# One-hot matrices of a dense graph: four edge chunks per Vector instruction, through a two-slot ring

## The chip, the cores and the metric

The kernel runs on one core of one Trainium2 chip. The metric is the device time of one execution in microseconds (us), median of the runs. Engines: TensorE (PE in the profile; PEld is its weight load), VectorE (DVE), ScalarE (ACT), GpSimd (POOL) and SyncE (SP). A name with a q (PEldq, DVEq, ACTq, POOLq) is the sequencer of that engine: register arithmetic, semaphore waits, branches.

## The reference, cut to what matters

Two layers of graph network and feed-forward work on 1250 nodes with 768 features. Both graph networks use the same 41250 edges, sorted by destination. The kernel turns them into two dense 1250 x 1250 matrices, once, near its beginning:

```python
MT[s, d] = sum of edge_weight[e] over the edges e with src[e] == s and dst[e] == d
CT[s, d] = number of edges e with src[e] == s and dst[e] == d
```

Everything behind that (low-rank adapter, GCN, mixture of experts, two attention layers over the graph, expert attention) is the same in both kernels.

## The kernel before, in words

`dense_graph` makes both matrices. The edges lie in `edge` as 330 chunks of 125 edges, a chunk across the partitions, with five numbers for each edge: source within its tile of 125 nodes (0 to 124), key (tile of the source times 1250, plus destination), and the weight in three bf16 parts whose sum is the fp32 weight. The destinations are cut into 50 windows of 25 nodes. For a window only the chunks that touch it are visited, `GR` = 4 chunks in a trip; the first and last chunk of each window are data (`lim_i`), so the loops have bounds in registers. In all there are 100 trips for the 50 windows, two for a window on the average.

For each chunk the engines make five bf16 matrices in SBUF: `A[:, g, 3]` (125 x 128, one-hot of the source), `A[:, g, 0..2]` (the same, times each weight part) and `G[:, g]` (125 x 250, one-hot of the key within the window). TensorE multiplies each of the four A by G and adds into one PSUM bank: four matmuls of 250 columns for a chunk, 16 for a trip (L426). Three go into the left half of the bank (MT), the fourth into the right (CT). ScalarE copies the finished bank into MT and CT (L463).

The work is shared so: DVE makes `A3` (L368), `G` (L370) and, for three chunks of four, `A0` (L373); ScalarE makes `A1`, every second `A2` and one `A0` by scaling `A3` (L455, seven instructions a trip); GpSimd makes the other `A2` (L290, two a trip). [...] `A` and `G` have four slots, one for each chunk of a trip, so every matmul and every one-hot instruction has a constant address. The hand-over is by chunk: `used` counts the chunks that TensorE is done with, `hot_one`, `hot_dve`, `hot_act` and `hot_pool` those that the makers have done. There is one order on each engine, written in the loops.

Of the kernel before, what the change touches and what calls it, by code (L numbers as in the profile page):

```python
# [13 lines left out]
BF16 = mybir.dt.bfloat16  # L14
# [189 lines left out]
def dense_graph(nc, low, cst, XT, MT, CT, ps):  # L204
# [3 lines left out]
    BY_ACT = 2  # L208
    with ExitStack() as c:
# [3 lines left out]
        def sem(name):  # L213
# [12 lines left out]
        act_edges, pool_edges = sb("act_edges", [EPC, GR, 5]), sb("pool_edges", [EPC, GR, 5])  # L226
# [14 lines left out]
        A = sb("A", [EPC, GR, 4, 128], BF16)  # L241
        G = sb("G", [EPC, GR, T * WIN], BF16)
# [4 lines left out]
        hot_one, hot_dve, hot_act, hot_pool, used, win_done, win_out = (  # L247
            sem("hot_one"), sem("hot_dve"), sem("hot_act"), sem("hot_pool"), sem("used"), sem("win_done"), sem("win_out"))
        copied, copied_act, copied_pool = sem("copied"), sem("copied_act"), sem("copied_pool")
# [13 lines left out]
        def count(eng, r):  # L263

            return eng.snap(r, min_val=0, max_val=NWIN * (NC_E + GR))

        @block.gpsimd
        def _(pool):
# [10 lines left out]
            pool.sem_inc(hot_pool, 1)  # L279
            begun = counter(pool, "begun_pool")  # L280
            with pool.Fori(0, NWIN) as w:
                first, end = limits(pool, w)
                with pool.Fori(first, end, GR) as ch:
                    at = count(pool, begun)
                    pool.wait_ge(hot_pool, at + 1)
# [6 lines left out]
                    pool.reg_add(begun, begun, GR)  # L292

        @block.vector
        def _(dve):
# [37 lines left out]
            nc.vector.memset(edge[:, NC_E:, :], -1.0)  # L333
            for i in range(2):
                nc.vector.tensor_copy(edge[:, 0:NC_E, i], ps[:EPC, i, 0:NC_E])
            link(nc.vector.tensor_copy(wrest[:], ps[:EPC, 2, 0:NC_E]))
            link(nc.vector.tensor_copy(wb[:], wrest[:]))
            link(nc.vector.tensor_copy(edge[:, 0:NC_E, 2], wb[:]))
            link(nc.vector.tensor_tensor(wrest[:], wrest[:], edge[:, 0:NC_E, 2], ALU.subtract))
            link(nc.vector.tensor_copy(wb[:], wrest[:]))  # L340
            link(nc.vector.tensor_copy(edge[:, 0:NC_E, 3], wb[:]))
            link(nc.vector.tensor_tensor(edge[:, 0:NC_E, 4], wrest[:], edge[:, 0:NC_E, 3], ALU.subtract))
# [12 lines left out]
            dve.sem_inc(hot_dve, 1)  # L355
            begun = counter(dve, "begun_dve")
            with dve.Fori(0, NWIN) as w:
                first, end = limits(dve, w)
                with dve.Fori(first, end, GR) as ch:
                    at = count(dve, begun)  # L360
                    dve.wait_ge(hot_dve, at + 1)
                    nc.vector.tensor_copy(mine[:], edge[:, bass.ds(ch, GR), :])
                    nc.vector.tensor_scalar(key[:], edge[:, bass.ds(ch, GR), 1], win_start[:, bass.ds(w, 1)], None,
                                            ALU.subtract).then_inc(copied, GR)
                    dve.wait_ge(copied, at + GR)
                    for g in range(GR):
                        dve.wait_ge(used, at + (g + 1))
                        nc.vector.tensor_scalar(A[:, g, 3, :], lo_iota[:], mine[:, g, 0:1], None,  # L368
                                                ALU.is_equal).then_inc(hot_one, 1)
                        last = nc.vector.tensor_scalar(G[:, g, :], key_iota[:].rearrange("p a w -> p (a w)"), key[:, g:g + 1],  # L370
                                                       None, ALU.is_equal)
                        if g != BY_ACT:
                            last = nc.vector.tensor_scalar(A[:, g, 0, :], lo_iota[:], mine[:, g, 0:1], mine[:, g, 2:3],  # L373
                                                           ALU.is_equal, ALU.mult)
                        last.then_inc(hot_dve, 1)
                    dve.reg_add(begun, begun, GR)

        @block.tensor
        def _(pe):
# [28 lines left out]
            pe.sem_inc(used, GR)  # L408
            begun = counter(pe, "begun_pe")
            with pe.Fori(0, NWIN // 2) as w2:  # L410
                for half in range(2):
# [4 lines left out]
                    nc.tensor.matmul(sums, zero_b[:, 0:128], zero_b[:], start=True, stop=False)  # L416
                    with pe.Fori(first, end, GR):
                        at = count(pe, begun)
                        for g in range(GR):
                            pe.wait_ge(hot_dve, at + (g + 2))  # L420
                            pe.wait_ge(hot_act, at + (g + 2))
                            if g % 2 == 0:
                                pe.wait_ge(hot_pool, at + (g + 3))
                            for i in range(4):
                                off = 256 * (i == 3)
                                last = nc.tensor.matmul(sums[:, off:off + T * WIN], A[:, g, i, :], G[:, g, :],  # L426
                                                        start=False, stop=False, skip_group_check=True)
                            last.then_inc(used, 1)
                        pe.reg_add(begun, begun, GR)
                    nc.tensor.matmul(sums, zero_b[:, 0:128], zero_b[:], start=False, stop=True).then_inc(win_done, 1)  # L430

        @block.scalar
        def _(act):
# [11 lines left out]
            def second_parts(w):  # L445
                first, end = limits(act, w)
                with act.Fori(first, end, GR) as ch:
                    at = count(act, begun)
                    act.wait_ge(hot_act, at + 1)
                    nc.scalar.activation(act_edges[:, :, 2:5], edge[:, bass.ds(ch, GR), 2:5], ACT.Copy).then_inc(copied_act, GR)  # L450
                    act.wait_ge(copied_act, at + GR)
                    for g in range(GR):
                        act.wait_ge(hot_one, at + (g + 1))
# [3 lines left out]
                        last.then_inc(hot_act, 1)  # L457
                    act.reg_add(begun, begun, GR)
# [9 lines left out]
            second_parts(0)  # L468
            with act.Fori(0, NWIN // 2 - 1) as w2:
                for half in range(2):  # L470
                    second_parts(w2 * 2 + half + 1)
                    copy_out(w2 * 2 + half, 5 + half)
            second_parts(NWIN - 1)
# [1748 lines left out]
```

## Time and profile before

| | us |
|---|---|
| median of 3 runs | 1988.19 (1984.78 to 1989.66) |
| the profiled execution | 1989.95 |
| its span | 1988.7 |
| the window loops of `dense_graph`, in the span | 66 to 363 |

The span is the profiled part of one execution. "Busy" counts engine instructions; sequencer instructions are listed by line apart, with minimum, median and maximum duration and the start of the first and the last.

### The profile page before, as it was taken

How to read it: one execution, taken by the hardware profiler on the slowest of the kernel's cores; microseconds unless marked ns; L12 is line 12 of the kernel's file. 1: busy time of each engine (PE TensorE's matmuls, PEld its weight loads, DVE VectorE, ACT ScalarE, POOL GpSimd, SP SyncE). 2: the span in 40 equal slices, each digit the busy share in tenths (PEclk: the TensorE clock that was granted, in tenths of full speed). 3: DMA queues.
4: the chain of work that ended last, by engine and by line, in shares of the span. 5: the costliest groups of instructions: out<-in, count | busy, mean ns of one | idle time of the engine just before them, and what ended most of it. 6: DMA issues, size and time to landing. Idle time of an engine off the chain costs nothing. (4 is left out here: it accounts for less than half of the span.)

```text
span 1988.7 us, 28918 instructions
## 1 busy us (share of the span) xinstructions
PE 1618.6 (81%) x8953; PEld 1209.9 (61%) x8954; DVE 1137.0 (57%) x2754; ACT 626.3 (31%) x1580; POOL 378.8 (19%) x441
## 2 busy tenths in 40 slices
PE   3788888989946999099258888799995999999997
PEld 2444444576546666055157778355553889888886
DVE  4888888731374212559989999434115455245254
ACT  1599999200020000041035555312002222122122
POOL 0466666500020002400000000300001810310300
PEclk9899999789955989599669999899997999999998
DMA  2000000100071685213002210110001100100111
GB/s 90 0 0 0 0 0 0 42 0 1 2 263 53 240 328 214 82 40 77 38 5 48 51 51 2 68 26 0 1 0 49 41 25 1 48 17 1 33 36 44
DMA packets 76782, 100.17 MB, mean 50 GB/s; under 512 B 33159, under 2 KB 57860, under 8 KB 75572
## 3 DMA queue, kind: packets, MB, share of 16 engines
q1 hardware_dynamic: 72536, 88.85, 14.0%
q0 software_dynamic: 2880, 7.00, 1.1%
q10 hardware_dynamic: 1280, 3.15, 0.4%
q8 instruction: 59, 0.97, 0.2%
q14 instruction: 27, 0.21, 0.0%
HBM read 87.97 MB, written 11.01 MB: 50 GB/s over the span
## 5 line engine op out<-in xcount | busy, mean ns | idle before, releaser
L1319 PE MATMUL ps<-B,gat_room 125*125 125x97 f32 x1600 | 199.1, 282 | 88.9 <-DVE gat_room L1279 88.9
L1319 PEld LDWEIGHTS ps<-B,gat_room 125*125 125x125 f32 x1600 | 186.6, 194 | 101.8 <-DVE gat_room L1279 99.4
L426 PE MATMUL ps<-g_G,g_A 125*128 125x250 bf16 x1600 | 212.2, 271 | 26.2 <-ACT g_A L455 9.6
L455 ACT ACTIVATE g_A<-g_A,g_act_edges 125x128 bf16<-125x128 bf16 x700 | 224.0, 391 | 10.0 <-DVE g_A L368 2.9
L426 PEld LDWEIGHTS ps<-g_G,g_A 125*128 125x128 bf16 x1600 | 132.6, 97 | 106.8 <-issue 54.3
L290 POOL TENSOR_SCALAR g_A<-g_lo_iota,g_pool_edges 125x128 bf16<-125x128 int16 x200 | 169.7, 851 | 71.4 <-PE ps L426 64.0
L1274 ACT ACTIVATE gat_room<-gat_room,g_scol 125x1250 f32<-125x1250 f32 x80 | 106.9, 1338 | 106.0 <-DVE gat_room L1268 106.0
L1084 DVE CUSTOM_DVE_ANT_0 g_junk<-g_srow,MN 125x1250 bf16<-125x1250 f32 x90 | 131.5, 1461 | 9.4 <-DMA g_srow<-ald 6.6
L1268 DVE SCALAR_TENSOR_TENSOR gat_room<-g_ab,g_scol 125x1250 f32<-125x1250 f32 x80 | 120.8, 1511 | 5.2 <-PE ps L1319 4.4
L1279 DVE SCALAR_TENSOR_TENSOR gat_room<-gat_room,CT 125x1250 f32<-125x1250 f32 x80 | 116.4, 1456 | 1.4 <-ACT gat_room L1274 1.3
L1660 POOL CAST a_wh<-a_raw 128x768 fp32r<-128x768 f32 x24 | 21.2, 882 | 496.4 <-PE ps L1690 250.0
L370 DVE TENSOR_SCALAR g_G<-g_key_iota,g_key 125x250 bf16<-125x250 int16 x400 | 114.9, 287 | 0.0
L368 DVE TENSOR_SCALAR g_A<-g_lo_iota,g_mine 125x128 bf16<-125x128 int16 x400 | 101.4, 254 | 4.8 <-PE ps L426 1.0
L373 DVE TENSOR_SCALAR g_A<-g_lo_iota,g_mine 125x128 bf16<-125x128 int16 x300 | 94.9, 316 | 0.0
L919 PEld LDWEIGHTS ps<-A,wi 128*128 128x128 f32 x576 | 76.0, 218 | 9.9 <-DMA wi<-in_L_ffn_wi_dram 4.7
L919 PE MATMUL ps<-A,wi 128*128 128x64 f32 x576 | 77.3, 303 | 5.2 <-DMA wi<-in_L_ffn_wi_dram 4.6
L981 DVE COPY A<-ps 64x384 f32<-64x384 f32 x32 | 17.5, 549 | 111.8 <-PE ps L931 111.8
L1261 PE MATMUL ps<-gat_room,B 128*125 128x384 f32 x240 | 79.4, 494 | 0.0
L1688 PE MATMUL ps<-xh,a_wh 128*128 128x500 f32 (+1 forms) x216 | 77.9, 361 | 1.1 <-DVE a_qkl L2058 1.1
L1170 POOL MEMSET A<- 125x10 f32 x1 | 0.1, 116 | 411.9 <-POOLq L1472 411.9
L1261 PE MATMUL ps<-gat_room,A 128*125 128x384 f32 x240 | 77.7, 486 | 0.0
L1689 PE MATMUL ps<-xl,a_wh 128*128 128x500 f32 (+1 forms) x216 | 77.5, 359 | 0.0
(339 smaller groups left out, 3262.6 us busy)
## 6 DMA issues: line engine op xcount, KB each, us to landing
wi<-in_L_ffn_wi_dram SPq DMA_DIRECT2D x16, 1152.0 KB, 9.0
wo<-in_L_ffn_wo_dram SPq DMA_DIRECT2D x16, 1152.0 KB, 11.7
g_ab<-abd SPq DMA_DIRECT2D x9, 1220.7 KB
gat_room<-in_L_gnn_W_dram SPq DMA_DIRECT2D x6, 1152.0 KB, 12.0
g_srow<-ald SPq DMA_DIRECT2D x9, 610.4 KB
a_raw<-in_L_ffn_Wqk_dram SPq DMA_DIRECT2D x12, 384.0 KB, 3.9
X<-in_x_dram SPq DMA_DIRECT2D x5, 750.0 KB
normd<-XN SPq DMA_DIRECT2D x5, 750.0 KB
```

The lines of the kernel that those rows point to most:

```text
L290: nc.gpsimd.tensor_scalar(A[:, g, 2, :], lo_iota[:], pool_edges[:, g, 0:1], pool_edges[:, g, 4:5], ALU.is_equal, ALU.mult).then_inc(hot_po ...
L368: nc.vector.tensor_scalar(A[:, g, 3, :], lo_iota[:], mine[:, g, 0:1], None, ALU.is_equal).then_inc(hot_one, 1)
L370: last = nc.vector.tensor_scalar(G[:, g, :], key_iota[:].rearrange("p a w -> p (a w)"), key[:, g:g + 1], None, ALU.is_equal)
L426: last = nc.tensor.matmul(sums[:, off:off + T * WIN], A[:, g, i, :], G[:, g, :], start=False, stop=False, skip_group_check=True)
L455: last = nc.scalar.activation(A[:, g, part, :], A[:, g, 3, :], ACT.Copy, scale=act_edges[:, g, part + 2:part + 3])
L919: last = nc.tensor.matmul(ps[:, 2 + i, f * CAP:(f + 1) * CAP], wi[:, e % RING, k, f * 128:(f + 1) * 128], xgT[:, q % 2, k, i * CAP:(i + 1) ...
L1084: nc.vector.tensor_tensor_reduce(out=rows["junk"][:], in0=rows["srow"][:, h % SRING, :], in1=MN[:, t, :], scale=1.0, scalar=-BIG, op0=ALU. ...
L1261: last = nc.tensor.matmul(ps[:NT, 4 + i % 4, 0:HALF], XT[:, k, t * NT:(t + 1) * NT], w[:, k, h * HALF:(h + 1) * HALF], start=(k == 0), sto ...
L1268: nc.vector.scalar_tensor_tensor(dst, rows["ab"][:, h % 2, 0, :], rows["scol"][:, 0, s, h:h + 1], rows["ab"][:, h % 2, 1, :], ALU.add, ALU ...
L1274: nc.scalar.activation(P, P, ACT.Exp, bias=rows["scol"][:, 1, s, h:h + 1]).then_inc(x_done, 1)
L1279: nc.vector.scalar_tensor_tensor(P, P, 2.0, ct, ALU.min, ALU.mult).then_inc(p_done, 1)
L1319: last = nc.tensor.matmul(ps[:NT, bank, at:at + C + 1], P[:, i % PR, t * NT:(t + 1) * NT], hx[:, s, h, :], start=(s == 0 and t % GO == 0), ...
```

## The change

`A` and `G` become a ring of `RING_G` = 2 slots, each of which holds a whole trip (four chunks), with the part ahead of the chunk, so that one instruction writes a contiguous stretch. DVE makes each kind of matrix for all four chunks by one `tensor_tensor`: `A3` (512 elements a partition), `G` (1000), `A0` and `A1` (512 each, `A3` times the weight part). ScalarE makes only `A2`, four instructions a trip. GpSimd makes no matrices; it fetches the trip's numbers from `edge` into `mine` (bf16) and `key` (int16) with two copies, and writes every number twice, so that all operands of DVE have an innermost pair of 2-byte elements with step 1. The key is no longer reduced by the window's start; DVE adds 25 to `key_iota` behind each window instead, between two waits. All semaphores count trips. `edge` is stored by kind. Which of the two slots is meant is in a register (`at % RING_G`), so the addresses of the matrices are now worked out in the loops, for DVE, ScalarE, GpSimd and TensorE. The closing matmul of a window has 2 columns instead of 512.

```diff
-    BY_ACT = 2
+    RING_G = 2
-        edge = sb("edge", [EPC, NC_E + GR, 5])
+        edge = sb("edge", [EPC, 5, NC_E + GR])
-        mine = sb("mine", [EPC, GR, 5])
-        key = sb("key", [EPC, GR])
+        mine = sb("mine", [EPC, RING_G, 3, GR, 2], BF16)
+        key = sb("key", [EPC, RING_G, GR, 2], I16)
-        A = sb("A", [EPC, GR, 4, 128], BF16)
-        G = sb("G", [EPC, GR, T * WIN], BF16)
+        A = sb("A", [EPC, RING_G, 4, GR, 128], BF16)
+        G = sb("G", [EPC, RING_G, GR, T * WIN], BF16)
...
+        def ring_slot(eng, at):
+            return bass.ds(eng.snap(at % RING_G, min_val=0, max_val=RING_G - 1), 1)
+        def hot_part(slot, part):
+            return A[:, slot, part, :, :].rearrange("p a g n -> p (a g) n")
+        def hot_key(slot):
+            return G[:, slot, :, :].rearrange("p a g n -> p (a g) n")
+        def in_pairs(x, m):
+            return x.rearrange("p g (m two) -> p g m two", two=2) if m is None else x.unsqueeze(2).broadcast_to([EPC, GR, m, 2])
+        def for_each_chunk(x, m):
+            return x.rearrange("p (m two) -> p m two", two=2).unsqueeze(1).broadcast_to([EPC, GR, m, 2])
...
(GpSimd, in the trip loop)
-                    nc.gpsimd.tensor_copy(pool_edges[:], edge[:, bass.ds(ch, GR), :]).then_inc(copied_pool, GR)
-                    pool.wait_ge(copied_pool, at + GR)
-                    for g in range(0, GR, 2):
-                        pool.wait_ge(used, at + (g + 1))
-                        nc.gpsimd.tensor_scalar(A[:, g, 2, :], lo_iota[:], pool_edges[:, g, 0:1], pool_edges[:, g, 4:5],
-                                                ALU.is_equal, ALU.mult).then_inc(hot_pool, 2)
+                    slot = ring_slot(pool, at)
+                    pool.wait_ge(hot_dve, at + 1)
+                    nc.gpsimd.tensor_copy(mine[:, slot, :, :, :].rearrange("p a i g t -> p (a i) g t"),
+                                          edge[:, 0:3, bass.ds(ch, GR)].unsqueeze(3).broadcast_to([EPC, 3, GR, 2])).then_inc(copied, 1)
+                    nc.gpsimd.tensor_copy(key[:, slot, :, :].rearrange("p a g t -> p (a g) t"),
+                                          edge[:, 4, bass.ds(ch, GR)].unsqueeze(2).broadcast_to([EPC, GR, 2])).then_inc(copied, 1)
...
(DVE, in the trip loop; the five lines of L362 to L374 go)
+                    dve.wait_ge(copied, at * 2 + 2)
+                    dve.wait_ge(used, at + 1)
+                    one = in_pairs(hot_part(slot, 3), None)
+                    nc.vector.tensor_tensor(one, for_each_chunk(lo_iota[:], 64), in_pairs(my[:, 0], 64),
+                                            ALU.is_equal).then_inc(hot_one, 1)
+                    nc.vector.tensor_tensor(in_pairs(hot_key(slot), None),
+                                            for_each_chunk(key_iota[:].rearrange("p a w -> p (a w)"), T * WIN // 2),
+                                            in_pairs(key[:, slot, :, :].rearrange("p a g t -> p (a g) t"), T * WIN // 2), ALU.is_equal)
+                    dve.wait_ge(hot_one, at + 1)
+                    for p in range(2):
+                        last = nc.vector.tensor_tensor(in_pairs(hot_part(slot, p), None), one, in_pairs(my[:, 1 + p], 64), ALU.mult)
+                    last.then_inc(hot_dve, 1)
+                    dve.reg_add(begun, begun, 1)
+                dve.wait_ge(hot_dve, count(dve, begun) + RING_G)
+                nc.vector.tensor_scalar(key_iota[:], key_iota[:], float(WIN), None, ALU.add).then_inc(moved, 1)
+                dve.wait_ge(moved, w + 1)
...
(TensorE, in the trip loop)
-                        for g in range(GR):
-                            pe.wait_ge(hot_dve, at + (g + 2))
-                            pe.wait_ge(hot_act, at + (g + 2))
-                            if g % 2 == 0:
-                                pe.wait_ge(hot_pool, at + (g + 3))
+                        slot = ring_slot(pe, at)
+                        pe.wait_ge(hot_dve, at + RING_G + 1)
+                        pe.wait_ge(hot_act, at + 2)
+                        for g in range(GR):
                             for i in range(4):
                                 off = 256 * (i == 3)
-                                last = nc.tensor.matmul(sums[:, off:off + T * WIN], A[:, g, i, :], G[:, g, :],
-                                                        start=False, stop=False, skip_group_check=True)
-                            last.then_inc(used, 1)
+                                last = nc.tensor.matmul(sums[:, off:off + T * WIN], hot_part(slot, i)[:, g, :], hot_key(slot)[:, g, :],
+                                                        start=False, stop=True, skip_group_check=True)
+                        last.then_inc(used, 1)
...
(ScalarE, in the trip loop)
-                        for part in (0,) * (g == BY_ACT) + (1, 2)[:1 + g % 2]:
-                            last = nc.scalar.activation(A[:, g, part, :], A[:, g, 3, :], ACT.Copy,
-                                                        scale=act_edges[:, g, part + 2:part + 3])
+                        last = nc.scalar.activation(hot_part(slot, 2)[:, g, :], hot_part(slot, 3)[:, g, :], ACT.Copy,
+                                                    scale=act_edges[:, g:g + 1])
```

## Rows read from the trace of the kernel before

**Rows 1.** Busy time per engine over the window loops (columns named in the row)
```profile
66.00:363.00 297.00, 242.21 (x1700) 142.23 (x1700) 263.72 (x1300) 269.64 (x899) 193.41 (x300) 0.99 0.00 0
```
**Rows 2.** Groups by line, 60 to 366 us: busy, mean ns of one | idle before
```profile
L455 ACT ACTIVATE g_A<-g_A,g_act_edges 125x128 bf16<-125x128 bf16 x700 | 224.0, 391 | 10.0 <-DVE g_A L368 2.9
L426 PE MATMUL ps<-g_G,g_A 125*128 125x250 bf16 x1600 | 212.2, 271 | 26.2 <-ACT g_A L455 9.6 <-DVE g_G L370 2.4 <-DVE g_A L373 0.2
L290 POOL TENSOR_SCALAR g_A<-g_lo_iota,g_pool_edges 125x128 bf16<-125x128 int16 x200 | 169.7, 851 | 71.4 <-PE ps L426 64.0 <-POOL g_pool_edges L286 6.1
...
L370 DVE TENSOR_SCALAR g_G<-g_key_iota,g_key 125x250 bf16<-125x250 int16 x400 | 114.9, 287 | 0.0
L368 DVE TENSOR_SCALAR g_A<-g_lo_iota,g_mine 125x128 bf16<-125x128 int16 x400 | 101.4, 254 | 4.8 <-PE ps L426 1.0
```
**Rows 3.** Timeline, ScalarE, two windows' worth from 197.9 us: start, us, what
```profile
197.90 0.37 ACT L463 ACTIVATE CT<-ps 125x250 f32 x1
198.16 0.21 ACT L450 ACTIVATE g_act_edges<-g_edge 125x12 f32 x1
198.41 2.25 ACT L455 ACTIVATE g_A<-g_A,g_act_edges 125x128 bf16<-125x128 bf16 x7
200.79 0.21 ACT L450 ACTIVATE g_act_edges<-g_edge 125x12 f32 x1
```
**Rows 4.** Timeline, TensorE matmuls and weight loads around a window's end
```profile
197.37 0.81 PEld L426 LDWEIGHTS ps<-g_G,g_A 125*128 125x128 bf16 x8 [0.36 <-issue]
198.19 0.10 PEld L430 LDWEIGHTS ps<-g_zero_b 125*128 125x128 bf16 x1
199.42 0.10 PEld L416 LDWEIGHTS ps<-g_zero_b 125*128 125x128 bf16 x1 [1.13 <-issue]
199.92 0.97 PEld L426 LDWEIGHTS ps<-g_G,g_A 125*128 125x128 bf16 x10 [0.40 <-issue]
```
**Rows 5.** TensorE's sequencer, by line: ns min/median/max, first and last start
```profile
L410 PEldq FUSED_REGOPS  x25: 59/65/65, 64.9 to 351.3; - x25
...
L254 PEldq FUSED_REGOPS  x75: 42/163/165, 65.6 to 357.2; - x75
L254 PEldq TENSOR_LOAD <-g_lim_i x50: 297/302/500, 65.0 to 356.8; - x50
L415 PEldq ALU_OP  x50: 36/36/39, 65.9 to 357.5; - x50
L265 PEldq FUSED_REGOPS  x100: 41/41/46, 66.7 to 360.0; - x100
L421 PEldq EVENT_SEMAPHORE  x400: 51/51/51, 68.5 to 362.2; - x134
L429 PEldq FUSED_REGOPS  x100: 78/83/93, 70.4 to 362.3; - x100
L417 PEldq COMPARE_BRANCH  x100: 76/147/253, 70.5 to 362.5; - x100
```
**Rows 6.** Sequencers ahead of instructions whose address is in a register
```profile
L286 POOLq FUSED_REGOPS  x100: 51/54/56, 65.9 to 357.6; - x100
L286 POOL COPY g_pool_edges<-g_edge x100: 198/230/328, 66.0 to 357.8; 125x20 f32 x100
...
L362 DVEq FUSED_REGOPS  x100: 71/74/77, 66.1 to 358.9; - x100
...
L450 ACTq FUSED_REGOPS  x100: 55/60/65, 67.7 to 359.4; - x100
```
**Rows 7.** DVE instructions of other sizes and types, by line and by timeline
```profile
364.19 2.08 DVE L597 TENSOR_TENSOR MT<-MT,ident 125x125 f32<-125x125 f32 x10 [2.54 <-PEq L209]
...
L597 DVE TENSOR_TENSOR MT<-MT,ident 125x125 f32<-125x125 f32 x10 | 2.1, 277 | 2.5 <-PEq L209 2.5
L664 DVE TENSOR_TENSOR X<-X,XN 125x768 f32<-125x768 f32 x5 | 4.4, 954 | 0.0
L337 DVE CAST g_wb<-g_wrest 125x330 bf16<-125x330 f32 x1 | 0.3, 334 | 0.0
```

More of the change, by code:

```diff
@@ L332, in _ @@
             dve.wait_ge(cols_ready, 1)
-            nc.vector.memset(edge[:, NC_E:, :], -1.0)
-            for i in range(2):
-                nc.vector.tensor_copy(edge[:, 0:NC_E, i], ps[:EPC, i, 0:NC_E])
+            nc.vector.memset(edge[:, :, NC_E:], -1.0)
+            nc.vector.tensor_copy(edge[:, 0, 0:NC_E], ps[:EPC, 0, 0:NC_E])
+            nc.vector.tensor_copy(edge[:, 4, 0:NC_E], ps[:EPC, 1, 0:NC_E])
             link(nc.vector.tensor_copy(wrest[:], ps[:EPC, 2, 0:NC_E]))
             link(nc.vector.tensor_copy(wb[:], wrest[:]))
-            link(nc.vector.tensor_copy(edge[:, 0:NC_E, 2], wb[:]))
-            link(nc.vector.tensor_tensor(wrest[:], wrest[:], edge[:, 0:NC_E, 2], ALU.subtract))
+            link(nc.vector.tensor_copy(edge[:, 1, 0:NC_E], wb[:]))
+            link(nc.vector.tensor_tensor(wrest[:], wrest[:], edge[:, 1, 0:NC_E], ALU.subtract))
             link(nc.vector.tensor_copy(wb[:], wrest[:]))
-            link(nc.vector.tensor_copy(edge[:, 0:NC_E, 3], wb[:]))
-            link(nc.vector.tensor_tensor(edge[:, 0:NC_E, 4], wrest[:], edge[:, 0:NC_E, 3], ALU.subtract))
+            link(nc.vector.tensor_copy(edge[:, 2, 0:NC_E], wb[:]))
+            link(nc.vector.tensor_tensor(edge[:, 3, 0:NC_E], wrest[:], edge[:, 2, 0:NC_E], ALU.subtract))
             dve.wait_ge(lim_T, 1)
@@ L358, in _ @@
                 first, end = limits(dve, w)
-                with dve.Fori(first, end, GR) as ch:
+                with dve.Fori(first, end, GR):
                     at = count(dve, begun)
[L361 to L365, printed above, removed]
-                    for g in range(GR):
[L367 to L376, printed above, removed]
@@ new lines, in _ @@
+                    slot = ring_slot(dve, at)
+                    my = mine[:, slot, :, :, :].rearrange("p a i g t -> p (a i) g t")
+                    dve.wait_ge(copied, at * 2 + 2)
[6 more added lines that the diff above has]
+                                            in_pairs(key[:, slot, :, :].rearrange("p a g t -> p (a g) t"), T * WIN // 2), ALU.is_equal)
@@ L407, in _ @@
             pe.wait_ge(iotas, 6)
-            pe.sem_inc(used, GR)
+            pe.sem_inc(used, RING_G)
             begun = counter(pe, "begun_pe")
@@ L448, in second_parts @@
                     at = count(act, begun)
+                    slot = ring_slot(act, at)
                     act.wait_ge(hot_act, at + 1)
[L450 to L451 removed]
+                    nc.scalar.activation(act_edges[:], edge[:, 3, bass.ds(ch, GR)], ACT.Copy).then_inc(copied_act, 1)
+                    act.wait_ge(copied_act, at + 1)
+                    act.wait_ge(hot_one, at + 1)
                     for g in range(GR):
[L453 to L458 removed]
+                        last = nc.scalar.activation(hot_part(slot, 2)[:, g, :], hot_part(slot, 3)[:, g, :], ACT.Copy,
+                                                    scale=act_edges[:, g:g + 1])
+                    last.then_inc(hot_act, 1)
+                    act.reg_add(begun, begun, 1)
             def copy_out(w, bank):
@@ L465, in copy_out @@
                 last.then_inc(win_out, 1)
-            second_parts(0)
+            last_parts(0)
             with act.Fori(0, NWIN // 2 - 1) as w2:
                 for half in range(2):
-                    second_parts(w2 * 2 + half + 1)
+                    last_parts(w2 * 2 + half + 1)
                     copy_out(w2 * 2 + half, 5 + half)
-            second_parts(NWIN - 1)
+            last_parts(NWIN - 1)
             copy_out(NWIN - 2, 5)
```

25 lines of the change are left out of this document (12 added, 13 removed).

## The prediction

> **What bounds the kernel now.** I read the time of the window loops first. They take 297 us for 50 windows of two trips, so 5.94 us a window, at a granted TensorE clock of 0.99 of the full 2.4 GHz; no DMA runs, and of the engines ScalarE is the busiest with 270 us and DVE next with 264 [rows 1]. The groups by line show what these consist of: 700 scalings on ScalarE (224 us, mean 391 ns, idle only 10 us before them), and 1,100 one-hot instructions on DVE [rows 2]. TensorE's 242 us are no measure, since the 271 ns of a matmul overlap with the next. For its real pace the timeline is the view: ten weight loads start within 0.97 us, about 0.106 us apart, which is 250 columns at 2.4 GHz; a trip's 16 matmuls need 16 x 0.106 = 1.70 us [rows 4]. ScalarE's timeline shows who sets the pace: seven scalings in 2.25 us, the next trip's copy at 200.79 us after the one at 198.16, a trip in 2.63 us; with the two copies out of PSUM for each window (0.26 us from L463 to the next copy, twice) and waits of a few tenths that makes the 5.94 [rows 3]. GpSimd's part waits for TensorE (64 us) and is not in the way [rows 2]. So ScalarE and DVE set the stage's pace together, and TensorE's array has 5.94 - 3.4 = 2.5 us a window to spare. The rest of the kernel does not depend on these loops except through their end.
>
> **What leaves.** ScalarE falls from seven to four scalings a trip, GpSimd loses its 170 us of matrices, and DVE's eleven one-hot instructions a trip become four. All of this is work on engines that are the bound now. The question is who is next.
>
> **DVE after.** No row shows a two-input instruction on 2-byte data. With 4-byte data it takes 1 element in 1.05 ns: (954 - 277) / (768 - 125) [rows 7]. One input at 4 bytes takes half of that (330 elements in 334 ns, of which some 155 are fixed), and one input at 2 bytes 0.28 ns: (287 - 254) / (250 - 128) [rows 2, 7]. Ten two-input instructions of 125 elements start within 2.08 us, 0.208 apart, so 0.08 us stays besides 125 x 1.05 [rows 7]. The trip streams 3 x 512 + 1000 = 2536 elements in four instructions. Bounds: 0.28 ns gives 0.71 + 0.32 = 1.03 us, 1.05 ns gives 2.66 + 0.32 = 2.98 us. Since halving the bytes halved the one-input rate, I take 0.53 ns for two inputs: 1.34 + 0.32 = 1.66 us a trip. Each window adds the drain before and behind the new `key_iota` instruction (about 0.29 us itself, as L370, and 0.2 for its two waits) and the reading of the limits, some 1.3 us on DVE as on the others. Together 2 x 1.66 + 1.8 = 5.1 us a window, or 7.8 at the upper bound. [...]
>
> ScalarE: 4 x 0.30 + 0.25 for its copy + about 0.3 of waits = 1.75 a trip, with 0.54 for the copies out and 0.5 for the loop edge 4.5 us a window. GpSimd: two copies of 24 and 8 elements, each near the 0.23 us of L286's 20 elements, some 1 us a trip with its register work [rows 6]. Both are covered by DVE's 1.66 and stay off the path; if that cover went, ScalarE at 4.5 would still be below everything else.
>
> **TensorE's sequencer after.** This is the part that costs. Today all addresses of the matmuls are constants. In every place where an address is in a register, the sequencer runs a fused register instruction ahead of the engine's: 54 ns on GpSimd, 60 on ScalarE, 74 on DVE [rows 6]. [...] The change puts the slot's register into both operands of all 16 matmuls of a trip; the 16 offsets in `A` all differ, those in `G` change with the chunk. I count one fused instruction ahead of each matmul. [...] Its unlisted gap comes from the first pass: from L410 at 64.9 us to L415 at 65.9 lie 0.065, 0.500 and 0.165 us of instructions and four gaps, so 0.06 us each [rows 5]. The two instructions of the matmul themselves cost the sequencer little today, at most what is left in the pace of 0.106; I take 5 ns. So 12 x (0.051 + 0.06 + 0.005) + 4 x (0.081 + 0.065) = 1.39 + 0.58 = 1.97 us a trip, more than the array's 1.70. And this sequencer is in order, so its loop edge no longer hides behind queued matmuls.
>
> Trip edge: L429 0.083, branch 0.147, L265 0.041 and the modulo for the slot about 0.08, two waits 0.05 + 0.04, five gaps 0.30: 0.74 us. Window edge: today 1.73 us pass between the last matmul's successor L430 (198.19) and the next L426 (199.92) when nobody is late [rows 4]; half the windows have no outer branch there, about 0.4 less. With L429, the branch and the slot's arithmetic in front, 1.85 us on the average. Window: 2 x 1.97 + 0.74 + 1.85 = 6.5 us. Times 50: 326 us against 297, **29 us more**. Waits on DVE and ScalarE cost nothing on top: with two slots they work a trip ahead, and 5.1 is under 6.5. The closing matmul's shrinking from 512 to 2 columns, 0.2 us of array, lies under the sequencer's 1.85 and gives nothing. In the prologue the columns of `edge` become contiguous, which saves DVE up to 1.3 us, but it then waits longer for L399: nothing.
>
> [...] The point of balance is (5.94 - 2.59) / 32 = 0.105 us a matmul; I estimate 0.123. The profiled execution took 1989.95 us, 1.8 over the median, of which the span is 1988.7. I take 25 rather than the full 29, as the gap is read from coarse stamps and some windows have one trip: 1989.95 + 25 = 2015, and 2013 against the median.
>
> [...] The two instructions of a matmul are issued almost for free now, with constant addresses [rows 4]. [...]
>
> **Rivals.** (1) *The sequencer's address work is cheaper, and DVE is the bound.* It needs under 0.105 us a matmul to win and under (5.1 - 2.59) / 32 = 0.08 to reach DVE's pace. For it: the compiler might share or hoist address arithmetic. Against: the fused instruction stands ahead of every such access in all 100 trips [rows 6]. Full price: 5.1 x 50 = 255, -42 us; in between, about -20: 1968. (2) *Weight load and matmul with register addresses are themselves slow to issue.* Nearest row: each like one more sequencer instruction without its body, a gap of 0.06 us. 32 x 0.06 = 1.9 us a trip, +190 us beyond the forecast: 2200. For it: today's cheap issue holds for constants only. Against: L426's first load of a chunk already waits for a count that is in a register, and the ten loads of three chunks still keep their 0.106 us [rows 4]. (3) *DVE streams one element a cycle*, because a pair of broadcast numbers is not taken two at a time: 7.8 us a window, 390 us, +93: 2081. GpSimd's copies getting between DVE's instructions would move DVE the same way, by perhaps 0.2 us a trip, which stays under TensorE's 6.5. (4) *Nothing measurable*: 0.105 us a matmul within 0.004, 1988.
>
> **Numbers.** A difference under 0.3% (6 us) can't be told from none. Forecast 0.46; rival 1 0.26; rival 2 0.13; rival 3 0.07; rival 4 0.08. So faster 0.26, same 0.08, slower 0.66. The likeliest case alone covers 1998 to 2058 (+70). The range 1960 to 2083 holds most of rival 1, rivals 3 and 4 and the forecast, and leaves out rival 2 and the deepest part of rival 1.
>
> **What the profile after would show.** TensorE: a fused register instruction with L426's line 1600 times, weight loads 0.12 us apart in place of 0.106, idle "issue" before them, and no wait for DVE or ScalarE of size. If the loads are 0.106 apart, rival 1 holds; 0.2 or more, rival 2. DVE: `tensor_tensor` of 512 elements near 0.42 us and of 1000 near 0.68 (0.69 and 1.20 in rival 3), and idle time that ends by L426. The stage should end at 363 + 25 = 388 us. The prediction is wrong if the loops are shorter than 297 us, if DVE is never kept waiting, or if the difference arises outside the loops.

## The result, and the profile after

The changed kernel takes 2040.19 us (median of 4 runs, 2034.86 to 2044.21) against 1987.91 for the kernel before in the same series (4 runs, 1984.78 to 1989.66): a ratio of 1.0265 [1.0247, 1.0283], 52 us slower. The forecast was 2013. The direction, the engine and the mechanism are those of the forecast; the loss is twice its 25 us.

The profiled execution has a span of 2041.9 us. The window loops now end near 418 us. Busy time per engine over them (the columns of [rows 1]):

```profile
66.00:418.00 352.00, 266.22 (x1700) 171.76 (x1700) 179.84 (x450) 173.36 (x600) 36.92 (x198) 0.94 0.00 0
```

DVE fell from 264 us to 180 and ScalarE from 270 to 173, while the stage grew from 297 us to 352. No engine is busy for more than 266 of 352 us, and the busy TensorE is overlap again. So the groups by line, 60 to 425 us (busy, mean ns of one | idle before, and what ended it), which answer to [rows 2] and [rows 7]:

```profile
L445 PE MATMUL ps<-g_G,g_A 125*128 x1600 | 239.8, 294 | 40.3 <-issue 35.6 <-ACT g_A L475 3.0 <-DVE g_A L391 1.7
L445 PEld LDWEIGHTS ps<-g_G,g_A 125*128 x1600 | 162.3, 101 | 122.3 <-issue 62.5
L475 ACT ACTIVATE g_A<-g_A,g_act_edges x400 | 127.8, 390 | 157.6 <-DVE g_A L384 156.3 <-ACT g_act_edges L471 1.3
L391 DVE TENSOR_TENSOR g_A<-g_A,g_mine x200 | 75.2, 417 | 0.0
L386 DVE TENSOR_TENSOR g_G<-g_key_iota,g_key 125x1000 int16 x100 | 67.2, 672 | 0.0
L384 DVE TENSOR_TENSOR g_A<-g_lo_iota,g_mine 125x512 int16 x100 | 42.5, 425 | 167.5 <-PE ps L445 164.7 <-POOL g_key L309 2.4 <-issue 0.2
```

Read them as a chain: ScalarE (A2) waits for DVE's `A3` (156 us), DVE's `A3` waits for TensorE to give a slot back (165 us), and TensorE waits almost only for "issue", its own sequencer. The matmul is now L445 and the one-hot instructions are L384 (`A3`), L386 (`G`) and L391 (`A0`, `A1`).

The sequencer of TensorE, by line (ns min/median/max, first and last start), answers to [rows 5]. The first row has no counterpart there:

```profile
L445 PEldq FUSED_REGOPS  x1600: 46/46/124, 69.0 to 417.1; - x178
L441 PEldq ALU_OP  x100: 32/34/36, 68.0 to 414.8; - x100
L448 PEldq FUSED_REGOPS  x100: 83/86/91, 71.3 to 417.2; - x100
L437 PEldq COMPARE_BRANCH  x100: 83/152/253, 71.5 to 417.4; - x100
L254 PEldq TENSOR_LOAD <-g_lim_i x50: 296/303/503, 64.4 to 410.9; - x50
```

One fused register instruction stands ahead of each of the 1600 matmuls, as forecast. How fast they go, and what lies around a trip, is in the timeline of all engines from 201 us (the stretch of [rows 3] and [rows 4]):

```profile
202.14 2.15 PEld L445 LDWEIGHTS ps<-g_G,g_A 125*128 x16 [0.52 <-issue]
202.17 2.30 PE L445 MATMUL ps<-g_G,g_A 125*128 x16 [0.26 <-issue]
202.66 0.23 DVE L395 TENSOR_SCALAR g_key_iota<-g_key_iota 125x250 int16<-125x250 int16 x1
...
204.80 0.42 DVE L384 TENSOR_TENSOR g_A<-g_lo_iota,g_mine 125x512 int16 x1 [1.91 <-PE ps L445]
205.08 2.14 PEld L445 LDWEIGHTS ps<-g_G,g_A 125*128 x16 [0.79 <-issue]
...
205.14 0.67 DVE L386 TENSOR_TENSOR g_G<-g_key_iota,g_key 125x1000 int16 x1
...
205.73 0.75 DVE L391 TENSOR_TENSOR g_A<-g_A,g_mine  x2
...
207.43 0.10 PEld L449 LDWEIGHTS ps<-g_zero_b 125*128 125x128 bf16 x1 [0.21 <-issue]
```

Sixteen weight loads take 2.14 us, the last one's 0.10 us included: (2.14 - 0.10) / 15 = 0.136 us apart. Then 0.79 us without a load until the next trip. Before, ten loads took 0.97 us [rows 4]: the first two start 0.015 us apart, the others 0.105 to 0.111. And while TensorE's sequencer works through a trip, DVE is idle for 1.9 us of it.

**A window, taken apart.** The 50 opening matmuls (L436) start from 65.9 to 411.6 us: 345.7 / 49 = 7.055 us a window, against (357.6 - 66.6) / 49 = 5.94 before. Some 0.05 us of this belongs to the first window alone, whose first load comes 3.3 us behind its opening matmul (2.2 us before). From the first load of a window to the first load of the next it is 7.00 us, against 5.90 before; 50 x 1.095 = 55 us. In both traces each of the 50 windows has 32 loads, so two trips. From the starts of all 1600 loads: a step inside a trip takes 0.141 us on the average, from the last load of a trip to the first of the next in the same window are 0.78 us, over a window's end 1.99. So 30 x 0.141 + 0.78 + 1.99 = 7.00.

### The profile page after: what moved, and what is told of

Its sections match the earlier page's. It is cut to its first block and busy times, and to the rows that moved or that the text cites. A ratio compares the mean times of both kernels' runs of the same rounds, so it can differ in the third digit from the quotient of the medians.

```text
span 2041.9 us, 28766 instructions
## 1 busy us (share of the span) xinstructions
PE 1638.4 (80%) x8953; PEld 1236.9 (61%) x8954; DVE 1055.6 (52%) x1904; ACT 529.9 (26%) x1280; POOL 223.3 (11%) x341
## 5 line engine op out<-in xcount | busy, mean ns | idle before, releaser
L445 PE MATMUL ps<-g_G,g_A 125*128 x1600 | 239.8, 294 | 40.3 <-issue 35.6
L445 PEld LDWEIGHTS ps<-g_G,g_A 125*128 x1600 | 162.3, 101 | 122.3 <-issue 62.5
L475 ACT ACTIVATE g_A<-g_A,g_act_edges x400 | 127.8, 390 | 157.6 <-DVE g_A L384 156.3
L384 DVE TENSOR_TENSOR g_A<-g_lo_iota,g_mine 125x512 int16 x100 | 42.5, 425 | 167.5 <-PE ps L445 164.7
L1710 PE MATMUL ps<-xh,a_wl 128*128 128x500 f32 (+1 forms) x216 | 77.1, 357 | 0.0
L391 DVE TENSOR_TENSOR g_A<-g_A,g_mine x200 | 75.2, 417 | 0.0
L951 PE MATMUL ps<-wo,A 128*64 128x384 f32 x192 | 69.5, 515 | 0.0
L386 DVE TENSOR_TENSOR g_G<-g_key_iota,g_key 125x1000 int16 x100 | 67.2, 672 | 0.0
```

What stands on the lines that cost most here:

```text
L445: last = nc.tensor.matmul(sums[:, off:off + T * WIN], hot_part(slot, i)[:, g, :], hot_key(slot)[:, g, :], start=False, stop=True, skip_gro ...
L475: last = nc.scalar.activation(hot_part(slot, 2)[:, g, :], hot_part(slot, 3)[:, g, :], ACT.Copy, scale=act_edges[:, g:g + 1])
L1710: return nc.tensor.matmul(out_, a[1], b[0], start=False, stop=last)
```

## The experiments

Every kernel below was timed in one series with the kernel before (medians of it 1987.15, 1985.97 and 1988.39 in the three series). "Window" is always the mean distance of the opening matmuls as above. It is the sharper measure: the part behind the loops takes between 1618 and 1628 us in the eleven traces, in no order that fits the edits, and the four runs of double_pe_const and of g_by_reg spread over 25 us. There are two sides to settle: is it really the address work in TensorE's sequencer, and what sets the size of its price?

**1. before_pe_reg: the address work alone, in the kernel before.** Everything stays as before; only TensorE's two operands are addressed through a register that always holds 0.

```diff
+            nought = counter(pe, "nought_pe")
...
+                        z = pe.snap(nought, min_val=0, max_val=1)
...
-    ... A[:, g, i, :], G[:, g, :],
+    ... A[:, bass.ds(z + g, 1), i, :].rearrange("p a n -> p (a n)"),
+        G[:, bass.ds(z + g, 1), :].rearrange("p a n -> p (a n)"),
```

> The kernel before, with one thing of the change: TensorE's operands A and G are addressed through a register (its value is always 0). Address theory: the sequencer needs 0.124 us for a matmul and 0.158 for the first of a chunk, and the three waits of each chunk on top: 2 x (2.12 + 0.5) + 0.73 + 1.88 = 7.8 us a window against 5.94, +95 us: 2083; at the least 7.0, +53. Hand-over and ring rivals: within 6 us of before, since nothing of the sharing changed.

Measured: 2122.81 us (2118.29 to 2122.94), ratio 1.0669 [1.0643, 1.0695]; window 8.59 us. The sequencer over the whole stage, and the maker of `A3` in the groups by line of 66 to 430 us (the loops end at 495 us):

```profile
L428 PEldq FUSED_REGOPS  x1600: 46/46/89, 68.5 to 494.4; - x178
```
```profile
L368 DVE TENSOR_SCALAR g_A<-g_lo_iota,g_mine 125x128 bf16<-125x128 int16 x342 | 90.6, 265 | 79.9 <-PE ps L428 78.2
```

The address work alone, without any of the rest of the change, costs this kernel 136 us, more than the change as a whole; DVE, which waited 1 us for TensorE before [rows 2], waits 78 in this stretch and 92 in the whole stage. I expected 95 us. The step between loads of one chunk is 0.136 us, but from chunk to chunk it is 0.47 (0.40 inside a trip, 0.88 over its end): the waits of each chunk (three counts before the first matmul), which lay behind queued matmuls (ten loads of three chunks keep their 0.106 us in [rows 4]), are now in line with everything else. 24 x 0.136 + 7 x 0.47 + 2.03 over the window's end = 8.6. That the changed kernel waits by trip and not by chunk is what spares it this.

**2. double_pe_const and double_reg: constants again, with two trips in one pass of the loop.** A ring of two slots needs no register if a pass of the loop does slot 0 and then slot 1. Loops step by `2 * GR`; a window with an odd number of trips would do one empty trip more (`edge` is padded by another trip; what it adds matches no key of the window), but here every window has two. `double_reg` has the doubled loop with the addresses still in registers; `double_pe_const` makes them constants on TensorE alone.

```diff
-                    with pe.Fori(first, end, GR):
+                    with pe.Fori(first, end, 2 * GR):
                         at = count(pe, begun)
-                        slot = ring_slot(pe, at)
+                        for h in range(2):
+                            slot = slice(h, h + 1)       (double_reg: ring_slot(pe, at + h))
...
-                        pe.reg_add(begun, begun, 1)
+                        pe.reg_add(begun, begun, 2)
```

> The changed kernel with two trips unrolled in each pass of the loops; every slot is still found through a register. One loop edge a window goes (0.15 of register work, 0.28 of branch on TensorE's sequencer, from the trace after), the 32 address instructions a window stay. Theory 'address work on TensorE's sequencer sets the pace': window 7.05 - 0.43 = 6.6 us, some 21 us less than the changed kernel, 2019, still 31 over before. Rival 'the hand-over between DVE, ScalarE and TensorE through two slots sets the pace': nothing is taken from it, 2035 to 2045. Rival 'TensorE's half-clock stretches cost the time': 2035 to 2045 too.

> As double_reg, but TensorE's addresses are constants (slot 0 for the first trip of the pass, slot 1 for the second); DVE, ScalarE and GpSimd keep registers. Address theory: TensorE's loads return to 0.106 us apart, the array needs 3.4 us a window, and DVE becomes the bound: 2 trips of 1.60 us (from the starts in the trace after) and an edge of about 1.9 give 5.1 us, stage about 258 us: 1988 - 39 = 1949, 90 under the changed kernel. Hand-over rival: no more than the 20 of double_reg. Clock rival: back near before only if the clock returns to 1.0.

Measured: double_reg 2021.35 us (2013.17 to 2026.55), ratio 1.0153 [1.012, 1.0186], window 6.64. double_pe_const 1946.7 us (1937.51 to 1962.52), ratio 0.9792 [0.9727, 0.9856], window 5.31. One pass for two trips saves the sequencer a branch and its neighbours, 0.41 us a window; the addresses on TensorE are worth 1.33 us a window, 67 us in 50 windows (75 by the medians), and without them the loss is a gain. The window of double_pe_const was expected at 5.1 us. Groups by line of double_pe_const, 66 to 335 us:

```profile
L454 PEld LDWEIGHTS ps<-g_G,g_A 125*128 125x128 bf16 x1600 | 149.4, 98 | 105.2 <-ACT g_A L485 73.8 <-issue 15.1 <-DVE g_A L399 0.8
L392 DVE TENSOR_TENSOR g_A<-g_lo_iota,g_mine 125x512 int16 x100 | 42.2, 422 | 87.5 <-issue 80.9 <-PE ps L454 4.1 <-POOL g_mine L314 2.4
```

There is no fused instruction on TensorE with the matmul's line any more, TensorE waits for the makers, and DVE waits 4 us for TensorE where it waited 144 in double_reg.

**3. double_all_const: constants on all four engines.** The same edit for DVE, ScalarE and GpSimd.

> As double_pe_const, with constant slots on all engines. Address theory: DVE's stream of 1.60 us a trip is the engine's own and its register work lies under it, so 0 to 10 us less than double_pe_const: 1940 to 1949. Rival 'DVE's sequencer, not its stream, sets DVE's pace': 20 us or more less than double_pe_const.

Measured: 1938.08 us (1934.44 to 1942.06), ratio 0.9741 [0.9718, 0.9765], window 4.95. The longest waits in 66 to 330 us (who, for whom: us in total, times, longest):

```profile
POOL g_mine L314 <- DVE g_A L399: 184.7, 98, 3.1
PEld ps L454 <- ACT g_A L485: 70.1, 50, 2.7
DVE g_A L392 <- issue: 66.7, 48, 1.4
ACT g_A L485 <- DVE g_A L392: 65.4, 49, 1.4
```

TensorE waits for ScalarE, ScalarE for DVE, and DVE for its own sequencer, 1.4 us once in each of 48 windows. DVE is the bound once TensorE's addresses are gone, near the pace that the forecast gave it, 5.1 us a window. The registers on the other three engines were not free, though. The medians of double_pe_const and double_all_const differ by 9 us, within the 0 to 10 that I expected, but the windows by 0.36 us, which is 18 us in 50 windows, close to the rival's 20. The starts of DVE's instructions show where it is: from `A3` to `A3` inside a window 1.60 us in both, so there the register work does lie under the instructions; from the end of a window's last product to the next `A3` 1.95 us with registers and 1.65 with constants.

**4. a_by_reg and g_by_reg: which operand costs.** The doubled loop, with only the weight load's operand, or only the moving operand, addressed by register.

```diff
-   hot_part(slot, i)[:, g, :], hot_key(slot)[:, g, :],
+   hot_part(slot, i)[:, g, :], hot_key(fixed)[:, g, :],      (a_by_reg; fixed = slice(h, h + 1))
+   hot_part(fixed, i)[:, g, :], hot_key(slot)[:, g, :],      (g_by_reg)
```

> Two trips a pass, as in double_reg, but only A (the weight load's operand) is addressed through the slot's register; G's addresses are constants. Theory (the price is the fused register instruction ahead of the load and its operations): still 1600 fused instructions, but those at each chunk's first matmul lose G's operations, 0.034 us each, 8 a window: 6.64 - 0.27 = 6.37 us a window, 13 us less than double_reg, about 2008. Rival (each of the two instructions of a matmul costs extra when its own operand is in a register): the matmuls are constant again, and half of the extra goes, 32 x 0.015 to 0.025 = 0.5 to 0.8 us a window on top: 5.6 to 5.9, 1970 to 1985.

> Two trips a pass, but only G (the matmul's moving operand) is addressed through the slot's register; A's addresses are constants. G's address is the same for the four matmuls of a chunk. Theory (the price is the fused instruction): only 400 of them, one a chunk, and the other 1200 matmuls issue as with constants: TensorE's sequencer falls to under the other engines' pace, window 5.3 as in double_pe_const, about 1947. Rival (register operands themselves are slow to issue): 1600 matmuls keep a part of the 0.03 us, window between 5.6 and 6.2, 1965 to 1995.

Measured: a_by_reg 1999.99 us (1997.61 to 2004.59), ratio 1.0062 [1.0041, 1.0083], window 6.26. g_by_reg 1957.66 us (1937.68 to 1964.03), ratio 0.982 [0.9758, 0.9881], window 5.31, to the hundredth that of double_pe_const. TensorE's sequencer ahead of the matmuls, a_by_reg and then g_by_reg:

```profile
L455 PEldq FUSED_REGOPS  x1600: 46/46/109, 68.8 to 377.4; - x178
```
```profile
L455 PEldq FUSED_REGOPS  x400: 46/46/109, 69.6 to 330.5; - x134
```

All 1600 matmuls of g_by_reg read an operand from a register's address, and their loads are 0.103 us apart on the average, as with constants: only the 400 that stand first in their chunk have a fused instruction; the address of `G` stays for four matmuls. DVE sets the window here, so 5.31 us alone would not show a small price; the sequencer's own starts do. Inside a trip two fused instructions of g_by_reg, with four loads and four matmuls between them, start as little as 0.124 us apart, 0.15 on the average. In narrow_mm below, with one load and one matmul between them, it is also 0.124, and 0.145 on the average. So the operand in a register costs nothing that can be seen; the fused instruction ahead does, one for every new address. In a_by_reg the commonest step is 0.124 us, as in the changed kernel, and the step to the next chunk falls from 0.161 us in double_reg to 0.133, by 0.03 (0.034 expected). The window falls by 0.38 us where I expected 0.27; the rest lies in the other steps and the edges. The rival, that loads and matmuls are slow to issue for themselves, wanted a window of 5.6 to 5.9 us for a_by_reg and of 5.6 to 6.2 for g_by_reg and falls with both. By time, g_by_reg's 1958 us lies between its forecast of 1947 and the rival's 1965.

**5. narrow_mm: does TensorE's array, or its clock, matter?** The changed kernel with 125 columns instead of 250 in each of the 1600 matmuls; it leaves out half of the sums.

```diff
-   nc.tensor.matmul(sums[:, off:off + T * WIN], ..., hot_key(slot)[:, g, :],
+   nc.tensor.matmul(sums[:, off:off + 125], ..., hot_key(slot)[:, g, 0:125],
```

> The changed kernel with all 1600 matmuls of the loops 125 columns wide instead of 250 (half of G is not multiplied, so half of the sums is left out). The array's work halves, and its activity with it, so the granted clock may fall. Address theory: 2035 to 2045, no change against the changed kernel, whatever the clock does. Clock rival: the time moves with the array's work, by 20 us or more.

Measured: 2041.69 us (2039.01 to 2044.46), ratio 1.0295 [1.0232, 1.0359]. Busy time per engine, 66 to 400 us, and the sequencer's row:

```profile
66.00:400.00 334.00, 254.94 (x1612) 167.66 (x1612) 172.67 (x432) 166.29 (x575) 34.18 (x194) 0.51 0.00 0
```
```profile
L445 PEldq FUSED_REGOPS  x1600: 46/46/124, 69.0 to 417.1; - x178
```

The first and the last fused instruction start at 69.0 and 417.1 us, as in the changed kernel, and the window is 7.055 us, to the last digit; each of the 50 opening matmuls starts within 0.03 us of its counterpart. The clock was granted at 0.51 of the full one, where the changed kernel has 0.93 in the same stretch. In the changed kernel 134 of the 153 steps inside a trip that are over 0.18 us start where the granted clock is 0.50, and they take about 0.207 us for 250 columns. Half of that, an estimated 0.104 us for 125 columns at the half clock, is about the 0.106 of 250 at the full one [rows 4]. So by this estimate a matmul's array time did not halve. What this run takes away are the 0.207 us steps, and that changes nothing. This run is also the cleanest view of the sequencer, because the array never holds it up: steps of 0.136 us, 0.90 from trip to trip, 2.02 over a window's end.

**6. no_a1: is the hand-over of the slots a second cause?** DVE waits 165 us for TensorE. If part of TensorE's time were a wait for DVE's late matrices, less work for DVE would help. This kernel does not make `A1`; TensorE multiplies zeros in its place.

```diff
-                    for p in range(2):
+                    for p in range(1):
                         last = nc.vector.tensor_tensor(in_pairs(hot_part(slot, p), None), one, in_pairs(my[:, 1 + p], 64), ALU.mult)
```

> The changed kernel without DVE's fourth instruction of a trip (A1, the second weight part; zeros are multiplied in its place). DVE has 0.34 us less a trip, the trip is handed over 0.34 us sooner. Address theory: 2035 to 2045, no change. Rival 'the hand-over of two slots sets the pace': 100 x 0.34 = 34 us less, 2006.

Measured: 2042.26 us (2027.21 to 2046.11), ratio 1.0279 [1.0202, 1.0356], window 7.055. The loops start 4.7 us later, because the zeros for `A` are written first. In the groups by line, DVE only waits longer:

```profile
L385 DVE TENSOR_TENSOR g_A<-g_lo_iota,g_mine 125x512 int16 x100 | 42.5, 425 | 200.8 <-PE ps L446 195.8 <-POOL g_key L310 3.9 <-POOL g_mine L308 1.0
```

The 42 us taken from DVE come back as 33 us more of waiting for TensorE (168 to 201 in all); TensorE's pace does not change.

**7. two_iotas: the last stall of DVE.** In double_all_const DVE ends each window by waiting for its last instruction, moving `key_iota` on and waiting for that; only then does its sequencer come to the next window's limits. Here there are two `key_iota`, for even and for odd windows. Each is moved on by two windows in the window before its own, behind the reading of the limits. The wait for the last instruction stays; it now stands behind the reading of the limits as well. To make room, the zeros shrink to 256 columns, read twice by the opening matmul.

```diff
-            with dve.Fori(0, NWIN) as w:
-                first, end = limits(dve, w)
+            with dve.Fori(0, NWIN // 2) as w2:
+              for half in range(2):
+                w = w2 * 2 + half
+                first, end = limits(dve, w)
+                dve.wait_ge(hot_dve, count(dve, begun) + RING_G)
+                dve.wait_ge(moved, w)
+                nc.vector.tensor_scalar(key_iota[:, 1 - half], key_iota[:, 1 - half], float(2 * WIN), None, ALU.add).then_inc(moved, 1)
...
-                dve.wait_ge(hot_dve, count(dve, begun) + RING_G)
-                nc.vector.tensor_scalar(key_iota[:], key_iota[:], float(WIN), None, ALU.add).then_inc(moved, 1)
-                dve.wait_ge(moved, w + 1)
```

> double_all_const with two key_iota tensors, one for even and one for odd windows; each is moved on by two windows at the start of the window before its own, so that DVE waits neither for its last instruction nor for the move. Theory (in double_all_const DVE sets the pace, and its window edge of 1.75 us holds about 0.35 us of drains): 4.95 us a window falls to 4.6, where ScalarE's 4.5 and TensorE's own edge stand next: 1938 - 15 = 1923. Rival (TensorE's or ScalarE's window edge already binds): 4.9 us a window, 1936.

Measured: 1892.58 us (1891.98 to 1893.43), ratio 0.9521 [0.9505, 0.9537]: 96 us under the kernel before and 148 under the changed one, by medians. The window is (261.3 - 67.3) / 49 = 3.96 us, where I had expected 4.6. DVE around a window's end in the timeline, double_all_const first:

```profile
201.78 0.74 DVE L399 TENSOR_TENSOR g_A<-g_A,g_mine 125x512 bf16<-125x512 bf16 x2
202.56 0.23 DVE L403 TENSOR_SCALAR g_key_iota<-g_key_iota 125x250 int16<-125x250 int16 x1
204.19 0.43 DVE L392 TENSOR_TENSOR g_A<-g_lo_iota,g_mine 125x512 bf16<-125x512 int16 x1 [1.40 <-issue]
```
```profile
204.17 0.75 DVE L405 TENSOR_TENSOR g_A<-g_A,g_mine 125x512 bf16<-125x512 bf16 x2
204.95 0.23 DVE L389 TENSOR_SCALAR g_key_iota<-g_key_iota 125x250 int16<-125x250 int16 x1
205.41 0.43 DVE L398 TENSOR_TENSOR g_A<-g_lo_iota,g_mine 125x512 bf16<-125x512 int16 x1 [0.23 <-POOL g_key L317]
```

From the end of the last product to the next `A3`: 1.67 us in the one, 0.49 in the other. What the wait had exposed is everything that stands behind it in DVE's sequencer (branch, limits, register work), 1.4 us that now lie under the instructions already queued. I had priced the stall by its own length, 0.35 us, and not by what it uncovers. The stage's bound moves on to TensorE's array. Busy time per engine, 66 to 266 us, and TensorE's loads in the groups by line, 66 to 330 us:

```profile
66.00:266.00 200.00, 194.65 (x1704) 158.59 (x1701) 178.37 (x450) 172.08 (x601) 59.72 (x200) 0.99 0.00 0
```
```profile
L457 PEld LDWEIGHTS ps<-g_G,g_A 125*128 125x128 bf16 x1600 | 148.7, 97 | 38.5 <-ACT g_A L488 17.4 <-DVE g_A L405 4.2
```

By the starts of its loads, 31 steps of 0.1065 us on the average (the usual step without registers is 0.106) and 0.61 at the window's end make 3.91 us from first load to first load; the 3.96 has the late start of the first window in it, as above. ScalarE had seemed to need 4.5 us a window. It needs less than 3.96: its 172 busy us of 200 are 3.4 us a window. The waits that I counted into its 4.5 are waits for others.

## Why the prediction was right in kind and short in size

- **The bound now.** Right. ScalarE and DVE were relieved of 96 and 84 us in the stage, and the time went to TensorE's sequencer.
- **DVE's cost.** Right. Estimated 0.53 ns an element and 1.66 us a trip. Measured (672 - 425) / (1000 - 512) = 0.51 ns an element in the groups by line, and the four instructions of a trip start 0.34, 0.59 and 0.34 us apart (204.80, 205.14 and 205.73 in the timeline after), 1.60 us from trip to trip where DVE does not wait (double_pe_const). Halving the bytes did halve the 1.05 ns of the 4-byte instructions [rows 7]. The bf16 products (512 elements, 417 ns) and the comparisons with int16 inputs (512 elements, 425 ns) take about the same. DVE's 5.1 us a window is 5.31 in double_pe_const, with DVE's registers, and 4.95 in double_all_const, without. Rival 3, which is the 1.05 ns on 2-byte data, is gone.
- **Address work, kind.** Right. One fused instruction for each of 1600 matmuls, both edges of the loop exposed. That the sequencer is in order shows in narrow_mm: between 69 and 417 us none of its instructions starts before the one ahead of it has ended, the loads aside (2438 pairs). By experiments 1 and 2 the address work costs 136 us in the kernel before (with the waits of each chunk that it exposes) and 67 us in the doubled loop. The edges were right too: 0.74 and 1.85 us forecast without the first matmul's own step of 0.15, so 0.89 and 2.00; measured 0.90 and 2.02 in narrow_mm.
- **Address work, size: the step that failed.** It is the sum "12 x (0.051 + 0.06 + 0.005) + 4 x (0.081 + 0.065)" = 1.97 us a trip. The mechanism stands and the term is too small. No run shows the 0.051 and the 0.081 us for a fused instruction that it starts from: they were my estimate; in the changed kernel and in narrow_mm it takes 0.046 us inside a chunk and 0.079 at a new one, and about 0.115 at a trip's first matmul. By the sum a step inside a trip takes (12 x 0.116 + 3 x 0.146) / 15 = 0.122 us. Measured is 0.136 in narrow_mm, where the array never holds the sequencer up. (The 0.141 of the changed kernel has the 0.207 us steps in it; they are made up at the edge of the trip, 0.78 us against 0.90 in narrow_mm.)

  By the stamps of narrow_mm the usual step is 0.124: 0.046 for the fused instruction (0.051 taken), 0.050 from its end to the load (0.06 taken), and 0.028 from the load to the next fused instruction (0.005 taken, for load and matmul). At each new chunk it is 0.158 (0.146 taken), 0.034 more, of which the longer fused instruction has 0.033. The first step of each trip takes 0.153 or more, and about one in ten of the others inside a chunk some 0.15, with nothing different in the code; no term stood for these, and why they are longer stays open.

  g_by_reg shows that the 0.028 is not the price of load and matmul: with four pairs between two fused instructions these start as close together as with one. The 5 ns for the pair were not too little. The fused instruction has a gap on either side, 0.078 us in all, and the sum counted one gap of 0.06.

  30 steps x 0.014 = 0.42 us a window, 21 us in 50 windows. The whole window was 2 x 1.97 + 0.74 + 1.85 = 6.53 us in the forecast and is 7.00 from first load to first load; the edges have the other 0.04.
- **The reduction from 29 to 25.** It had no ground: "some windows have one trip" is false here, as every window has two. The unreduced sum was the better number. The account of the difference: 54.7 us between the first and the last opening matmul (345.7 against 291.0), less 0.7 us because the loops begin earlier (65.9 for 66.6), less 0.8 us behind them (2041.9 - 411.6 against 1988.7 - 357.6), gives the 53.2 us by which the spans differ; the medians differ by 52.3. So nothing of size arose outside the loops. The stage grew by 55 us and not by 25. Of the 30 us, 21 are the failed step, 4 the reduction, 2 the edges, 2 the window before, which is 5.90 us by its loads and not 5.94, and about 1 is rounding.
- **A reading that was loose.** Ten loads within 0.97 us do not give 0.106 us if all are evenly apart; they do because the first two start 0.015 us apart. The 0.106 is right.
- **Bounds.** The measured 16 x 0.136 = 2.2 us a trip is above the 1.97 taken, and 2040 lies in the likeliest case's own range of 1998 to 2058. No run shows what the 70 us of its upper end are made of. 32 times a window, small terms decide.
- **The rivals.** Rival 2 has no such price in the runs: g_by_reg issues 1600 matmuls with a register's address 0.103 us apart, the pace of constants, and in narrow_mm 0.028 us pass from a load to the next fused instruction, where the rival has two gaps of 0.06. Rivals 1 and 4 fall with the time.
- **What the profile after would show.** 1600 fused instructions: yes. Loads 0.12 us apart: 0.136. Idle "issue" before them and no wait for makers of size: yes, 35.6 us ahead of the matmuls against 3.0 + 1.7 for the makers. DVE's 0.42 and 0.68 us: 0.425 and 0.672. The stage's end at 388 us: 418.
- **The clock.** I read 0.99 before and expected nothing of it. It fell to 0.94 in the loops, and where it stood at 0.50 loads are 0.207 us apart, 250 columns. narrow_mm, whose windows start at the same times without such steps, shows that this costs nothing: what the array is late it makes up while the sequencer is at the loop's edge, 0.78 us from load to load there against 0.90. The 2.4 GHz of the forecast rests on the loads alone: 250 columns in 0.106 us are 2.36 a ns at a granted 0.99 [rows 1, 4].

## What to carry to other kernels

In these runs an index in a register was free on an engine that is behind its work (DVE inside a window, 1.60 us a trip either way), cost something where the sequencer is exposed (0.3 us at DVE's window edge), and was dear on the sequencer that feeds short instructions (TensorE's, 67 us in 1600 matmuls from double_reg to double_pe_const). So count the new addresses for each short instruction, measure one step (here 0.136 us in narrow_mm against 0.106 with constants) and compare it with what the engine needs, before choosing a ring over constant slots; unrolling by the ring's length keeps the ring and makes every address constant. A wait at the end of a loop's body was alike: in two_iotas its price was not its own length, 0.35 us by estimate, but the register work behind it, 1.4 us, which then ran under queued instructions. With the doubled loop and constant addresses, the one-hot work for four chunks at a time is 2% to 3% faster than the kernel before, and 5% with the second `key_iota`; about 67 us of addresses on TensorE had hidden that. How much the doubled loop alone would give the kernel before was not tried.

## What the hardware showed that I had not expected

- In narrow_mm a fused register instruction ahead of a weight load usually takes 46 ns, and a step with it 0.124 us; with one operand's address kept over four matmuls the other three cost nothing that can be seen (g_by_reg, 400 instead of 1600, still as little as 0.124 us from one to the next).
- With 125 columns the TensorE clock was granted at 0.51 over 334 us, with 250 columns at 0.93 in the same stretch, at the same rate of instructions.
- GpSimd's small copies were longer where DVE's two-input instructions followed each other closely. The same two copies, in the same GpSimd code, took 0.21 and 0.22 us on the average in double_reg, where DVE waits between trips, and 0.49 and 0.28 in double_pe_const, where it does not (groups by line, 66 to 400 and 66 to 330 us):

```profile
L316 POOL CAST g_key<-g_edge x100 | 21.7, 217 | 0.0
L314 POOL CAST g_mine<-g_edge x100 | 21.4, 214 | 302.4 <-DVE g_A L399 282.6 <-issue 19.9
```
```profile
L314 POOL CAST g_mine<-g_edge x99 | 48.2, 487 | 187.9 <-DVE g_A L399 187.5 <-issue 0.2
L316 POOL CAST g_key<-g_edge x99 | 27.5, 278 | 0.0
```

In double_all_const, with constant addresses on GpSimd, it is the second copy that is long, 0.41 us after 0.21. What holds the copies up was not tried; in two_iotas it begins to count, as DVE waits 5 us in all for this copy.
